# Expert selection on the logits, tile tables in three stages, and a two-step move of the start of the expert work

### Which function is being tuned?

```python
x = x + xattn(layernorm(x), ctx, ctx, Wq, Wk, Wv, Wo, bo, masks)   # 8 batches of 256 tokens, width 256, 16 heads of 16
flat_x = layernorm(x).reshape(-1, 256)                             # 2048 tokens
gate = softmax(flat_x @ w_gate.T)                                  # 8 experts
topk_scores, topk_idx = top_k(gate, 2)
cw = (one_hot(topk_idx, 8) * topk_scores[..., None]).sum(axis=1)
h = gelu(einsum('td,edh->teh', flat_x, W1) + b1)                   # hidden width 1024, exact gelu
y = einsum('teh,ehd->ted', h, W2) + b2
x = x + einsum('ted,te->td', y, cw)
```

### What does the change do?

The experts of a token are now chosen on the raw logits (a difference, a comparison with a margin that is zero or tiny by the order of the experts, a sum) and no longer on the gates, so `choose` stands ahead of the exponential; `less_max`, `compare` and `ranks` are gone. The tables are filled in three stages: five tiles from the counts through batch 5, two from those through batch 6, and the rest from the final counts. The table arithmetic itself is rewritten with fewer dependent operations, and outside stage 0 it is spread over the units, up to 12 pieces in each, where before all of it ran at once. The first unit moves from step 74 to step 76, and the steps run to 99. The eight DMAs of empty rows are issued from step 93, ahead of the final table and of tile 7. The first addition into the output no longer waits for the stores of batches 6 and 7; tiles 5 and 7 wait for them. `divide` interleaves its two halves. The inner lines of the final stage's arithmetic are left out below.

```diff
--- before.py
+++ after.py
     REGION = NT * P + TS
-    SURE = (3, 2, 2)
+    SURE = (5, 2)
     EARLY = sum(SURE)
     WHOLE = TOP * NT * P // TS - EARLY
...
     CHUNKS = NT * P // TS
-    UNIT_STEP = 74
...
     BACK = dict(div=20, divide=21, ao=22, aT=23, o=27, add=28, store=30, ln2=32, norm2=33, y=34, yT=35)
-    ROUTE = dict(logits=38, less_max=39, gate_exp=40, gates=41, compare=42, rank=44, tags=46, count=50, places=51,
-                 rows=52, scatter=54)
+    ROUTE = dict(logits=38, choose=39, gate_exp=40, gates=42, tags=46, count=50, places=51, rows=52, scatter=54)
     LATE_BACK = {
         4: dict(div=52, divide=53, ao=54, aT=55, o=57, add=58, store=59, ln2=59, norm2=59, y=61, yT=62),
         5: dict(div=59, divide=59, ao=60, aT=61, o=61, add=62, store=63, ln2=62, norm2=63, y=64, yT=65),
         6: dict(div=67, divide=67, ao=68, aT=69, o=69, add=70, store=71, ln2=71, norm2=71, y=72, yT=73),
         7: dict(div=77, divide=77, ao=79, aT=79, o=81, add=81, store=83, ln2=81, norm2=82, y=84, yT=84)}
     LATE_ROUTE = {
-        1: dict(logits=60, less_max=60, gate_exp=60, gates=61, compare=61, rank=62, tags=62, count=63, places=63,
-                rows=64, scatter=64),
-        2: dict(logits=63, less_max=63, gate_exp=64, gates=65, compare=65, rank=66, tags=66, count=66, places=67,
-                rows=67, scatter=67),
-        3: dict(logits=66, less_max=67, gate_exp=67, gates=68, compare=68, rank=69, tags=69, count=69, places=70,
-                rows=70, scatter=71),
-        4: dict(logits=75, less_max=75, gate_exp=77, gates=77, compare=77, rank=78, tags=78, count=80, places=80,
-                rows=80, scatter=81),
-        5: dict(logits=86, less_max=86, gate_exp=88, gates=88, compare=88, rank=89, tags=89, count=91, places=91,
-                rows=91, scatter=92)}
-    LISTED = {0: (2, 68), 1: (3, 72), 2: (4, 82), 3: (5, 93)}
-    START, LAST = -16, 98
+        1: dict(logits=60, choose=60, gate_exp=61, gates=62, tags=62, count=62, places=62, rows=63, scatter=63),
+        2: dict(logits=63, choose=63, gate_exp=64, gates=65, tags=65, count=65, places=65, rows=65, scatter=66),
+        3: dict(logits=66, choose=66, gate_exp=67, gates=68, tags=68, count=68, places=69, rows=69, scatter=70),
+        4: dict(logits=74, choose=74, gate_exp=75, gates=76, tags=76, count=76, places=76, rows=77, scatter=78),
+        5: dict(logits=86, choose=86, gate_exp=88, gates=88, tags=88, count=89, places=89, rows=89, scatter=90)}
+    LISTED = {0: (3, 70), 1: (4, 79), 2: (5, 92)}
+    START, LAST = -16, 100
     due = {s: {} for s in range(START, LAST)}
...
         b2_d = b2.rearrange("(o e) d -> o e d", o=1)
-        SP_TILES = {69: (0, 1), 74: (2,), 77: (3,), 80: (4,), 85: (5,), 88: (6,)}
+        SP_TILES = {71: (0, 1), 76: (2,), 79: (3,), 82: (4,), 86: (5,), 90: (6,)}
+        ENDS_STEP = 93
 
         def sp_tile(i):
...
             if i == 0:
-                for n in range(5):
-                    sp.wait_ge(st_list[n].sem, 16 * TT * TOP)
+                for n in range(1, 6):
+                    sp.wait_ge(st_list[n % KEPT].sem, 16 * TT * TOP * (n // KEPT + 1))
                 sp.wait_ge(st_zero.sem, 16)
-            for k, n in ((1, 5), (2, 6)):
+            for k, n in ((1, 6),):
                 if i == sum(SURE[:k]):
                     sp.wait_ge(st_list[n % KEPT].sem, 16 * TT * TOP * (n // KEPT + 1))
             if i == EARLY:
                 sp.wait_ge(st_list[7 % KEPT].sem, 2 * 16 * TT * TOP)
-                sp.wait_ge(ld_xg[0].sem, 16 * ((i + 1) // 2))
-                sp.wait_ge(ld_xg[1].sem, 16 * (i // 2))
-                for f in range(NE):
-                    z = sp.value_load(zrow[0:1, f:f + 1], min_val=f * REGION, max_val=f * REGION + REGION - TS)
-                    st_zero.after(sp.dma_start(lists[bass.ds(z, TS), :].rearrange("(t p) e -> p t e", p=P), zero[:]))
                 sp.wait_ge(st_zero.sem, 16 * (NE + 1))
...
 
+        def empty_ends():
+            sp.wait_ge(zrow_done.sem, 1)
+            for f in range(NE):
+                z = sp.value_load(zrow[0:1, f:f + 1], min_val=f * REGION, max_val=f * REGION + REGION - TS)
+                st_zero.after(sp.dma_start(lists[bass.ds(z, TS), :].rearrange("(t p) e -> p t e", p=P), zero[:]))
...
                 sp.wait_ge(*emptied_at("o", n))
-                st_x2.after(sp.dma_start(out_d[n], x2[:, n * TT:(n + 1) * TT]))
...
                     store(now["store"])
+                if s == ENDS_STEP:
+                    empty_ends()
                 if s in SP_TILES:
...
 
-        POOL_TILES = {82: 0, 86: 1, 91: 2, 95: 3}
+        POOL_TILES = {84: 0, 88: 1, 92: 2, 96: 3}
 
         def add_to_output(i):
             pool.wait_ge(slot_done.sem, i + 1)
             if i:
                 pool.wait_ge(st_y[(i - 1) % 4].sem, scatters(i - 1))
             else:
-                pool.wait_ge(st_x2.sem, st_x2.value)
+                pool.wait_ge(st_x2.sem, 16 * 7)
+            for k in range(len(SURE)):
+                if i == sum(SURE[:k + 1]):
+                    pool.wait_ge(st_late[k].sem, 16)
             for t in range(HT[i]):
...
                 return v.rearrange("p (e o) -> p e o", o=1).to_broadcast(shape)
 
...
+            def prefix(dst, v):
                 ready()
...
+                done(dve.tensor_tensor(prod[:], over(v, [P, NE, NE]), less[:], ALU.mult))
                 yield
                 ready()
...
+                done(dve.tensor_reduce(dst[:], prod[:], AX.X, ALU.add))
                 yield
 
...
+            def assign(k, n, start, rows_each):
                 shape = [P, n, NE]
...
+                done(dve.tensor_tensor(rise[k][:, 0:NE - 1], step_[k][:, 1:NE], step_[k][:, 0:NE - 1], ALU.subtract))
+                done(dve.tensor_tensor(beyond[k][:, 0:n], over(upto[k][:], shape), along(number[:, 0:n], shape),
+                                       ALU.is_le))
                 yield
                 ready()
...
+                done(dve.tensor_tensor(risen[k][:, 0:n], beyond[k][:, 0:n], over(rise[k][:], shape), ALU.mult))
+                done(dve.tensor_reduce(owner[k][:, 0:n], beyond[k][:, 0:n], AX.X, ALU.add))
                 yield
                 ready()
...
+                done(dve.tensor_reduce(picked[k][:, 0:n], risen[k][:, 0:n], AX.X, ALU.add))
+                done(dve.tensor_scalar(table[:, 1, start:start + n], owner[k][:, 0:n], float(NE - 1), None, ALU.min))
                 yield
                 ready()
...
+                done(dve.scalar_tensor_tensor(picked[k][:, 0:n], number[:, 0:n], float(rows_each), picked[k][:, 0:n],
+                                              ALU.mult, ALU.add))
                 yield
                 ready()
...
+                return dve.tensor_scalar(table[:, 0, start:start + n], picked[k][:, 0:n], step_[k][:, 0:1],
+                                         float(NE * REGION), ALU.add, ALU.min)
 
             if stage == 0:
                 dve.wait_ge(pool_r.sem, POOL_R)
             b, filled, _, _ = misc.take(("total", stage), READS["total"])
+            counts = bank[b][:, 0:NE]
             dve.wait_ge(pe_misc.sem, filled)
             ready()
...
+            if stage < len(SURE):
+                n, start = SURE[stage], sum(SURE[:stage])
+                emptied[b].after(dve.tensor_tensor(passed[:, :, 0:CHUNKS], along(counts, [P, NE, CHUNKS]),
+                                                         over(bounds[:], [P, NE, CHUNKS]), ALU.is_ge))
+                yield
+                dve.wait_ge(*emptied_at("total", stage))
+                done(dve.tensor_reduce(full[:], passed[:, :, 0:CHUNKS], AX.X, ALU.add))
+                yield
+                ready()
+                done(dve.tensor_tensor(left[:], full[:], taken[:], ALU.subtract))
+                yield from prefix(pre[0], left[:])
+                ready()
+                done(dve.tensor_tensor(upto[0][:], pre[0][:], left[:], ALU.add))
+                done(dve.tensor_tensor(shift[0][:], taken[:], pre[0][:], ALU.subtract))
+                yield
+                ready()
+                done(dve.scalar_tensor_tensor(step_[0][:], shift[0][:], float(TS), base[:], ALU.mult, ALU.add))
+                done(dve.tensor_scalar(late[:], pre[0][:], float(n), None, ALU.min))
+                yield
+                ready()
+                done(dve.scalar_tensor_tensor(in_whole[:], upto[0][:], float(n), late[:], ALU.min, ALU.subtract))
+                last = yield from assign(0, n, start, TS)
+                table_done.after(last)
+                done(dve.tensor_tensor(taken[:], taken[:], in_whole[:], ALU.add))
+                yield
+                return
+            zrow_done.after(dve.tensor_tensor(zrow[:], counts, base[:], ALU.add))
+            emptied[b].after(dve.scalar_tensor_tensor(left[:], taken[:], -float(TS), counts, ALU.mult, ALU.add))
             yield
             dve.wait_ge(*emptied_at("total", stage))
...
+            shape = [P, NE, 2 * WHOLE]
```

(117 more changed lines are left out.)

113 lines of the change are left out of this document (22 added, 91 removed).

### Where does the old version spend its time?

How to read it: one execution, slowest core, us unless ns; L and a number is a source line. 1 busy time by engine, 2 the same in 40 slices (tenths; PEclk the granted TensorE clock), 3 DMA queues, 4 the chain that set the end, 5 groups by cost and what they waited for, 6 DMA issues and landing times. The chain is left out here.

```text
span 534.2 us, 10553 instructions
## 1 busy us (share of the span) xinstructions
PE 464.2 (87%) x3742; PEld 397.4 (74%) x3742; DVE 378.7 (71%) x857; ACT 337.0 (63%) x571; POOL 165.4 (31%) x199
## 2 busy tenths in 40 slices
PE   4897999999989866676997858599999999999993
PEld 3455666666756644466997858599999999999992
DVE  3267686776777775648884996288778888788762
ACT  1123775776666443549578644388769889788880
POOL 5023231342322585300503616122223212312323
PEclk9999999999999866869999788799999999999998
DMA  6575623324220132771657729968777987988822
GB/s 222 172 211 160 206 109 120 129 89 159 85 81 4 51 104 83 264 282 36 211 190 210 192 81 267 259 203 250 211 209 228 291 260 220 290 250 242 271 37 29
DMA packets 68933, 93.04 MB, mean 174 GB/s; under 512 B 6928, under 2 KB 55696, under 8 KB 68880
## 3 DMA queue, kind: packets, MB, share of 16 engines
q1 hardware_dynamic: 59648, 81.41, 46.3%
q0 software_dynamic: 7152, 9.46, 9.3%
q10 hardware_dynamic: 2080, 1.49, 0.9%
HBM read 63.01 MB, written 14.26 MB: 145 GB/s over the span
## 5 line engine op out<-in xcount | busy, mean ns | idle before, releaser
L1223 PE MATMUL S<-xgT,Q 128*128 128x256 f32 (+1 forms) x736 | 139.7, 290 | 8.9 <-DVE xgT L758 7.1
L534 POOL DMA_INDIRECT out<-y,slot x39 | 71.4, 1831 | 187.9 <-DVE y L782 111.5
L1223 PEld LDWEIGHTS S<-xgT,Q 128*128 128x128 f32 x736 | 117.7, 198 | 10.2 <-issue 9.9
L864 DVE TENSOR_REDUCE nmax<-S 128x4 f32<-128x1024 f32 x64 | 78.4, 1225 | 45.7 <-PE S L1323 43.3
L1223 PE MATMUL S<-xgT,K 128*128 128x256 f32 (+1 forms) x368 | 105.7, 287 | 0.0
L1073 ACT ACTIVATE hf<-S,b1c 128x256 f32<-128x256 f32 (+1 forms) x184 | 70.3, 433 | 55.3 <-PE S L1223 49.5
L1148 ACT ACTIVATE prob<-S 128x1024 f32<-128x1024 f32 x64 | 65.6, 1026 | 37.3 <-PE S L1346 36.6
L768 DVE TENSOR_TENSOR hp<-hf,hp 128x512 fp32r<-128x512 f32 (+1 forms) x92 | 55.8, 607 | 28.9 <-ACT hp L1086 28.8
L1223 PEld LDWEIGHTS S<-xgT,K 128*128 128x128 f32 x368 | 73.1, 199 | 0.0
L735 DVE TENSOR_TENSOR K<-w_in,Q 128x1024 fp32r<-128x1024 f32 x46 | 56.3, 1225 | 20.3 <-ACT Q L1042 20.3
L1238 PE MATMUL bank<-W2p,hp 128*128 128x256 f32 x528 | 68.4, 286 | 0.7 <-DVE y L778 0.5
(11 more groups left out here) (182 smaller groups left out, 725.9 us busy)
## 6 DMA issues: line engine op xcount, KB each, us to landing
w_in<-in_W SPq DMA_DIRECT2D x46, 1024.0 KB, 7.5
K<-flat_k SPq DMA_DIRECT2D x24, 256.0 KB, 2.4
Q<-flat_q SPq DMA_DIRECT2D x24, 256.0 KB
xg<-lists SPq DMA_DIRECT2D x16, 265.0 KB, 5.7
b_in<-in_b SPq DMA_DIRECT2D x23, 128.0 KB, 6.3
lists<-zero SPq DMA_DIRECT2D x9, 265.0 KB, 4.7
cin<-in_ctxT SPq DMA_DIRECT2D x8, 256.0 KB, 3.6
xin<-in_x SPq DMA_DIRECT2D x8, 256.0 KB, 4.1
```

The costliest lines, as they stand in the source:

```text
L534: st_y[i % 4].after(pool.indirect_dma_start(out=out, out_offset=bass.IndirectOffsetOnAxis(ap=slot[i % 4][:, t:t + 1], axis=0), in_=y[i % 2 ...
L864: max_done.after(dve.tensor_reduce(nmax[n % 4][:, :, :, m].rearrange("p t r -> p r t"), S1[:].rearrange("p r (t k) -> p r t k", t=TT), AX. ...
L1223: ins = pe.matmul(h_bank[pair][:, u, 0:n], W1p[k][a][:, kc, m * P:(m + 1) * P], xgT[k][c][:, kc, 0:n], start=(j == 0), stop=(j == len(term ...
```

### What were the times without the change?

| what | value |
|---|---|
| median of the timed runs | 534.23 us |
| profiled execution, its own time | 535.47 us |
| span of the profiled execution | 534.2 us |
| TensorE busy in the span | 464.2 us (87%) |
| VectorE busy | 378.7 us (71%) |
| ScalarE busy | 337.0 us (63%) |
| mean granted TensorE clock | 0.938 of full speed |
| moved by DMA | 93.04 MB, 174 GB/s |

### What was predicted before the run?

The prediction took TensorE to be short of work between 280 and 340 us, with 18.5 us idle. Its terms, 5 + 8 + 2 + 1 - 3 = 13 us of gain, led to 521 us, range 513 to 529 us.

### Faster or slower?

The kernel now needs 3.8% less time.

The changed kernel takes 514.11 us (median of four runs, 513.29 to 514.63) against 533.78 us for the kernel before in the same runs: a ratio of 0.9618, with a 95% interval of 0.9568 to 0.9668, so 19.7 us or 3.8% faster. Its profiled execution has a span of 512.0 us.

A forecast was written before the change was run, and what follows sets the result against it.

The forecast's parts named there:

- the late start: First table waits for batch 5 and first unit stands two steps later: estimated cost 3 us, partly paid by the second table.
- Choosing on logits frees VectorE for perhaps 1 us: On VectorE, choosing the experts on logits was to free perhaps 1 us, entered as +1 in the sum.
- The first wait taken away, 5 us: Before 300 us, VectorE's 6.41 us standstill ahead of a slot copy goes; 5 us of TensorE idle time counted as gained.
- Eight of the 13.2 idle microseconds behind 300 us: Behind 300 us, spread table arithmetic and earlier empty rows were to gain about 8 of 13.2 us of TensorE idle time.
- TensorE's clock, 2 us: Between 280 and 340 us, the clock of 0.84 and 0.93 should rise as TensorE idles less: about 2 us more.
- The gain reaches the end whole: The later tiles keep TensorE busy throughout, so the whole gain of 13 us should reach the end.
- the ending that the prediction held against itself (539 us): Late start costs about 10 us, empty rows behind tile 6 still hold tile 7; only 5 us come back: about 539 us.

### Why was the prediction right in its direction and its range, and where it missed?

In this part, stretches of a kernel are counted in its profile between five events: the row maxima on VectorE of attention steps 48 and 63, TensorE's first expert product, and its transposes of tile 4 and of tile 7. Equal code differs there by up to 2 to 3 us from profile to profile.

**The main cause of the 19.7 us is a shorter way from the logits to the chosen experts, and so to the first tiles, which the prediction hardly counted.** With the ranking put back on the gates (three groups' gates one step earlier for it) and everything else of the change kept, the kernel took 528.26 us: 13.9 us of the gain are gone. That is its worth inside the new schedule, whose routing steps stand closer together; the ranking alone in the old schedule was not measured. The second large part is the stretch from tile 4 to tile 7, 11.9 us shorter, of which 11.2 us stayed with the ranking on the gates. The finer wait for the output stores makes 4.7 us of it: alone on the kernel before, it gave 4.8 us (529.86 us). Moving only the second table of the kernel before gave 6.3 us (528.56 us). These figures overlap and don't add up to 19.7 us, since the ranking also pays for the late start.

**Choosing on logits frees VectorE for perhaps 1 us, and the late start costs 3 us: this step failed, by the size of its first term.** The prediction counted the ranking only as VectorE time that it frees, and set the two terms together at -2 us. The profiles show +7.6 us there: 4.1 us between the row maxima of steps 48 and 63, none to the first unit, and 3.5 us from there to tile 4. Not all of the last 3.5 us need be the ranking's: moving only the second table took 2.9 us off that stretch too. The ranking isn't a matter of busy time but of latency. VectorE needed 7.8 us from batch 5's logits to its chosen experts in the kernel before (4.2 us of them for the first table, which stood in between), 6.3 us when it ranked the gates in the new schedule, and 1.4 us when it ranked the logits. TensorE's waits for chosen experts fell from 12.4 us in all to 0.99 us. TensorE's counts, the list rows, GpSimd's scatters and the first table all hang behind that choice. This is also what pays for the late start. The first unit comes 40.6 us behind step 63 in both kernels, although its table now waits for batch 5. With the ranking on gates the stretch took 44.2 us, so the late start costs 3.6 us without the ranking, near the 3 us that were set for it.

**The first wait taken away, 5 us: right.** The kernel with only that part ran 4.8 us faster, and the 6.41 us for which VectorE had stood in front of tile 4's slot copy were gone.

**Eight of the 13.2 idle microseconds behind 300 us: about right in size, wrong in its cause.** From tile 4 to tile 7 the changed kernel takes 11.9 us less, of which 4.7 us belong to the store wait, so 7.2 us are left. The prediction gave them to the earlier issue of the empty rows and to the spread of the table arithmetic. Both fall: with the empty rows put back in front of tile 7 the kernel took 516.45 us (1.3 us more, intervals overlapping, and the stretch the same to 0.1 us), and with the tables at once 514.74 us. SyncE walks its queue in order. It reaches the empty rows when tile 6's last load is out. That load follows an addition on VectorE, which ended at 319.9 us before and at 299.2 us in the changed kernel. Before, the addition stood close behind the final table (ready at 317.4 us); in the changed kernel the table was ready 6.7 us ahead of it (292.5 us). The prediction took the empty rows to follow the table and left this load out; that size and measurement agree here is in part luck. What is left as the cause is the table's arithmetic, 7.5 us instead of 10.4 us in one piece, and its place, three units earlier, which is worth 1 to 4 us (517.08 us with the table at once and back in its old unit). No run put the old arithmetic back, so its 3 us are argued from the lengths. About 3 us of the stretch are not assigned to a single part.

**TensorE's clock, 2 us: the direction is right, the size wasn't measured.** In the three stretches of 20 us from 280 us on, the granted clock went from 0.84, 0.93 and 0.84 to 0.91, 0.90 and 0.93, so it rose in two of three. The clock also acts where the prediction didn't look. Moving the second table of the kernel before by two steps, which took 4.2 us of arithmetic from in front of the first unit, made the kernel 6.3 us faster (528.56 us). The granted clock between 230 and 240 us was 0.55 before and 1.00 there. In the changed kernel the first unit still begins at the low clock (0.50 between 220 and 230 us, first product at 226.4 us), so part of this is left.

**The gain reaches the end whole: right.** The stretch behind tile 7 is 1.8 us shorter, within the scatter of that column.

Of the ending that the prediction held against itself (539 us), one half came true: the empty rows do wait behind tile 6 on SyncE's queue, and TensorE still waits 2.27 us for tile 7's rows, against 5.36 us before. But the stretch up to there is 11.9 us shorter all the same, and the late start of 10 us did not come.

### What carries over to other kernels?

Price an operation that decides what is done next by the time from its input to its result, exponentials and neighbours on the in-order queue included, and not by its busy time: that was 6.3 against 1.4 us for one batch here, where the busy time of ranking all eight batches fell by 4.1 us (11.2 to 7.1 us). Before moving an issue to an earlier place in an in-order queue, look at what the instruction just ahead of it waits for, since the issue can't pass that: the eight DMAs of empty rows, issued from an earlier step, still began only when tile 6's last load was out, and moving them back cost 1.3 us or less. And a wait for several stores on one semaphore should be as fine as its reader needs: the first addition into the output waited for the stores of two batches whose rows it never touches, and that cost 4.8 us.

### What did the runs show of the hardware?

- Work on VectorE ahead of a dense phase of TensorE can cost more than its own length. Moving the second table's 4.2 us away from in front of the first unit gained 6.3 us (4.4 to 8.2 us by the interval). With them TensorE ran its first units mostly at 1.2 GHz (a granted clock of 0.55 for 10 us) and without them at 2.4 GHz (1.00); that the clock makes the difference is read from the profiles and not tested by itself. The Trainium skill, TensorE: Matmul & The Clock Gate, Part 1, states that the low clock is the default and that activity releases it; the trace agrees, with 0.55 around a first product that stood behind 3.76 us of idle time and 1.00 where none stood in front of it.
- Small operations of VectorE with no wait between them start closer together than dependent ones. In the kernel that ranks on the gates in the new schedule, two operations of 128x128 elements start 0.20 us apart where they are independent (two comparisons, at 208.09 and 208.29 us), and 0.33 us where the second waits for the first by a semaphore (a sum and the reduction of its result, at 208.94 and 209.27 us), though each lasts 0.29 us. The Trainium skill, VectorE: DVE Perf Modes, Rules for kernel authors, advises fewer operations and not fewer semaphores for a chain. This trace differs in the second half: the wait goes with 0.13 us each time on operations of this size.
- In the changed kernel eight DMA issues with a register load each keep SyncE for 9.4 us (300.44 to 309.83 us), longer than the 5.40 us that the last of them then takes to land.
- GpSimd issues indirect scatters of 128 rows one behind the other 1.27 us apart, and the last of the changed kernel landed 2.67 us after its issue, at 214.48 us. They release the loads of tile 0 there, with the table ready at 212.74 us.
